# Scoring stage of a two-layer graph kernel: the row numbers of the gathers are made by ScalarE, and GpSimd issues each group's eight gathers in a row

### Which function is being tuned?

```python
q = (node_features @ Wq.T + bq).reshape(N, H, D)
k = (node_features @ Wk.T + bk).reshape(N, H, D)
scores = jnp.sum(q[src] * k[dest], axis=-1) / jnp.sqrt(jnp.float32(D))
scores = scores + attention_mask
```

### What does the change do?

GpSimd no longer copies records. ScalarE makes the row numbers of a whole group with one instruction, eight numbers in each partition, taken from column C_DST of the records. It does so three groups ahead: its step for group g first makes those of group g + 3 and then does the lines of group g. It waits, as GpSimd's copy did, until the gathers that used the same ring slot of `sc_idx` have landed (those of group g - 1). The buffer `sc_idx` now holds one number for each tile, not sixteen. GpSimd waits once a group for the row numbers (`s_idx`, now counted in groups) and once for the product, and then issues the eight gathers in a row. The increment of `s_turn` comes once a group, not once a gather. What is computed is the same.

```diff
--- before.py
+++ after.py
@@ -892,7 +892,7 @@
         ranks = sb("sc_ranks", [P, SG, WC], F32)
         step_of = sb("sc_slot_steps", [PARTS, 2, WC], F32)
         onep = sb("sc_ones", [PARTS, P], F32)
-        idx = sb("sc_idx", [P, RING, SG, R], I32)
+        idx = sb("sc_idx", [P, RING, SG], I32)
         kg = c.vals[:, 0:RING * SG * F].rearrange("p (r x) -> p r x", r=RING)
         prod = c.vals[:, RING * SG * F:(RING + 1) * SG * F]
         dot = sb("sc_dots", [P, SG, H], F32)
@@ -920,24 +920,14 @@
                 pool.memset(c.trail[:, :, :], -BIG).then_inc(s_init, 1)
                 pool.memset(onep[:, :], 1.0).then_inc(s_init, 1)
 
-                def index(g, r, k):
-                    if k == 0:
-                        wait_count(pool, s_k[r], (g - r) * (16 * SG // RING))
-                    pool.tensor_copy(idx[:, r, k, :], c.rec[:, bass.ds(g * SG + k, 1), :].rearrange("p t r -> p (t r)")
-                                     ).then_inc(s_idx, 1)
-
                 def gather(g, r):
+                    pool.wait_ge(s_idx, g + 1)
                     wait_count(pool, s_prod, g - RING + 1)
+                    pool.sem_inc(s_turn, 1)
                     for k in range(SG):
-                        ahead, slot, there = (g, r, True) if k + 1 < SG else group_at(g, r, 1, NS)
-                        if there:
-                            index(ahead, slot, (k + 1) % SG)
-                        pool.wait_ge(s_idx, SG * g + k + 1)
-                        pool.sem_inc(s_turn, 1)
                         pool.indirect_dma_start(kg[:, r, k * F:(k + 1) * F], None, c.k_dram[:, :],
-                                                bass.IndirectOffsetOnAxis(ap=idx[:, r, k, C_DST:C_DST + 1], axis=0)
+                                                bass.IndirectOffsetOnAxis(ap=idx[:, r, k:k + 1], axis=0)
                                                 ).then_inc(s_k[r], 16)
-                index(0, 0, 0)
                 each_group(pool, gather, groups=NS)
 
             @block.vector
@@ -1029,6 +1019,10 @@
 
             @block.scalar
             def _(act):
+                def index(g, r):
+                    wait_count(act, s_k[r], (g - r) * (16 * SG // RING))
+                    act.activation(idx[:, r, :], c.rec[:, bass.ds(g * SG, SG), C_DST], ACT.Copy).then_inc(s_idx, 1)
+
                 def lines(g, r):
                     if r % 2 == 0:
                         return
@@ -1041,7 +1035,12 @@
                         act.wait_ge(s_shift, g - 1)
                     act.activation(c.idt[:, 1:P + 1], psi[:, 0:P], ACT.Copy).then_inc(s_idk, 2)
 
-                each_group(act, lines, rings=2, groups=NS)
+                def step(g, r):
+                    for by, work in ((3, index), (0, lines)):
+                        at, slot, there = group_at(g, r, by, NS)
+                        if there:
+                            work(at, slot)
+                each_group(act, step, lead=3, rings=2, groups=NS)
 
             @block.tensor
             def _(pe):
```

### Where does the old version spend its time?

How to read it: one execution, slowest core, us unless ns; L and a number is a source line. 1 busy time by engine, 2 the same in 40 slices (tenths; PEclk the granted TensorE clock), 3 DMA queues, 4 the chain that set the end, 5 groups by cost and what they waited for, 6 DMA issues and landing times. The chain is left out here.

```text
span 5269.8 us, 92538 instructions
## 1 busy us (share of the span) xinstructions
PE 3144.0 (60%) x23217; PEld 2620.2 (50%) x23218; DVE 2710.9 (51%) x7267; ACT 1162.6 (22%) x2974; POOL 3658.7 (69%) x5014
## 2 busy tenths in 40 slices
PE   6544444444356666666245547777765577777776
PEld 5433333333244444444134436666664467666775
DVE  7655555555354444444742225556556544444445
ACT  0111111110000000000011116666674222222222
POOL 1688888888688888888257776556532577777773
PEclk9766565665676666766555557778787899999998
DMA  2222222221322222222011114444452233333333
GB/s 88 82 71 78 73 79 72 73 78 45 102 70 68 70 69 70 70 70 69 17 36 53 53 61 130 118 121 131 125 131 79 72 76 77 77 77 77 77 77 80
DMA packets 332380, 414.38 MB, mean 79 GB/s; under 512 B 65472, under 2 KB 248698, under 8 KB 331289
## 3 DMA queue, kind: packets, MB, share of 16 engines
q1 hardware_dynamic: 224120, 235.21, 14.8%
q0 software_dynamic: 108192, 178.36, 13.0%
HBM read 258.34 MB, written 155.00 MB: 78 GB/s over the span
## 5 line engine op out<-in xcount | busy, mean ns | idle before, releaser
L1306 POOL DMA_INDIRECT dst_rows_dram<-we_rows,we_idx x832 | 806.7, 970 | 549.3 <-issue 404.7
L1838 POOL DMA_INDIRECT ed_bg<-b_rows_dram,ed_idx x832 | 808.9, 972 | 262.4 <-issue 244.7
L937 POOL DMA_INDIRECT vals<-k_rows_dram,sc_idx x832 | 831.2, 999 | 148.7 <-POOL sc_idx L926 133.8
L689 POOL DMA_INDIRECT records_dram<-rec_out,row_idx x784 | 785.9, 1002 | 209.2 <-POOL rec_out L676 165.0
L1054 PE MATMUL ps_q<-tab 128*128 x1664 | 376.9, 418 | 417.6 <-DVE tab L950 417.4
L1054 PEld LDWEIGHTS ps_q<-tab 128*128 128x128 f32 x1664 | 349.2, 319 | 445.1 <-issue 445.1
L1872 DVE TENSOR_TENSOR vals<-vals,ps_ed_s 128x128 f32 x832 | 239.0, 287 | 389.7 <-PE ps_ed_s L1969 299.6
L982 DVE TENSOR_TENSOR vals<-ps_q,vals 128x1024 f32<-128x1024 f32 x104 | 127.4, 1225 | 600.9 <-DMA vals<-k_rows_dram,sc_idx 600.9
L1351 DVE TENSOR_TENSOR vals<-vals,ps_block_sums 128x128 f32 x1072 | 307.0, 286 | 217.5 <-PE ps_block_sums L1439 60.0
L1429 PE MATMUL ps_v<-value_tab,tab 128*128 x1664 | 373.5, 395 | 73.3 <-issue 71.8
L1948 PE MATMUL ps_z<-ident,ed_bg 128*128 128x128 f32 x832 | 243.7, 293 | 243.7 <-DMA ed_bg<-b_rows_dram,ed_idx 243.1
(11 more groups left out here) (366 smaller groups left out, 7827.6 us busy)
## 6 DMA issues: line engine op xcount, KB each, us to landing
dst_rows_dram<-zero_rows SPq DMA_DIRECT2D x94, 753.0 KB
we_dst_rows<-dst_rows_dram SPq DMA_DIRECT2D x134, 528.0 KB
tab<-lanes_dram SPq DMA_DIRECT2D x104, 256.0 KB, 3.4
ed_lane_rows<-lanes_dram SPq DMA_DIRECT2D x104, 256.0 KB
vals<-k_rows_dram,sc_idx POOLq DMA_INDIRECT x832, 2.6
dst_rows_dram<-we_rows,we_idx POOLq DMA_INDIRECT x832, 2.3
ed_bg<-b_rows_dram,ed_idx POOLq DMA_INDIRECT x832
records_dram<-rec_out,row_idx POOLq DMA_INDIRECT x784
```

Source lines behind the costliest of these rows:

```text
L689: pool.indirect_dma_start(c.rec_rows, bass.IndirectOffsetOnAxis(ap=idx[:, b, j:j + 1], axis=0), out[:, b, j, :], None, bounds_check=SLOTS ...
L937: pool.indirect_dma_start(kg[:, r, k * F:(k + 1) * F], None, c.k_dram[:, :], bass.IndirectOffsetOnAxis(ap=idx[:, r, k, C_DST:C_DST + 1], a ...
L1306: pool.indirect_dma_start(c.d_dram[:, :], bass.IndirectOffsetOnAxis(ap=idx[:, r, k:k + 1], axis=0), rows[:, r, k, :], None).then_inc(s_sen ...
L1838: pool.indirect_dma_start(bg[:, r, k * F:(k + 1) * F], None, c.b_dram[:, :], bass.IndirectOffsetOnAxis(ap=idx[:, r, k:k + 1], axis=0)).the ...
```

### What were the times without the change?

| | us |
|---|---|
| median of 3 runs | 5291.77 |
| lowest and highest of them | 5274.97, 5295.26 |
| the profiled execution | 5271.54 |
| its span, first to last instruction | 5269.8 |
| GpSimd busy | 3658.7 |
| TensorE busy | 3144.0 |
| VectorE busy | 2710.9 |
| ScalarE busy | 1162.6 |

### Did it help?

The edit saved 1.5% of the run time.

The changed kernel takes 5215.0 us, the median of four runs (5186.9 to 5224.8); the kernel before took 5293.5 us on the same occasions. The ratio is 0.985, with an interval of 0.982 to 0.989: 1.5% faster, some 78 us. A second round on another occasion gave 5217.7 against 5292.0 us, ratio 0.987 (0.984 to 0.989). The forecast of 5205 us lies 10 us under the median, and the range held it.

What follows compares the result with a forecast made beforehand. GpSimd's pace was taken to bound scoring, the stage changed. Spacing 58, held copies 18, held gathers 0 and pauses 9 summed to 85 us; off the 5291.8 us median that is 5207, stated as 5205 us, range 5155 to 5250.

Steps and rivals of the forecast that it cites:

- The bound: Scoring goes at GpSimd's pace; VectorE's product waits 600.9 us for gathered rows, in 104 groups out of 104.
- the wait that the prediction said would never decide: ScalarE's row numbers for group g + 3 wait for gathers of g - 1; score lines behind need g, landing later.
- Spacing, 58 us: Scoring's gathers in rows of eight without copies: spacing from 1.33 to 1.26 us, 0.07 x 832 = 58 us saved.
- Held copies, 18 us: Scoring's GpSimd copies take 18 us beyond their undisturbed time; this goes when the copies go.
- Pauses, 9 of 13 us: Eight GpSimd standstills of 1.82 us in scoring cost 13 us; a shorter loop body should remove 9 us.
- Held gathers, no change: Scoring's gathers starting inside certain VectorE instructions run longer; 33 us before and after, range 0 to 61 us.
- The block comparison's part: Scoring: VectorE's 0.56 us comparison as second chance to hold a gather, 0.11 us a group on average.
- Averaging over starts spread evenly: Held gathers in scoring estimated with starts even over 1.26 us: (0.19 + 0.11) x 104 = 31 us.
- The lock rule: GpSimd and VectorE share a port pair, first comer fully blocks the other; by it the sum is some 40 us smaller.
- holding in step with the row: Rival: in scoring both VectorE comparisons hold the next gather every group, 74 us instead of 33; 5248 us, chance 0.10.
- The other rivals: TensorE becomes bound, 5254 us, chance 0.03; pace moves to ScalarE, 5292, 0.04; GpSimd's queue lacks room, 5368, 0.02.
- the slower rival: Rows of eight find no room in GpSimd's queue; spacing 1.50 us as in placing, 5368 us, chance 0.02.

Runs made afterwards that it cites:

- Experiments 3: Changed kernel, but GpSimd makes a group's eight row numbers itself with one 128x8 copy, ScalarE none: 5215.6 us, ratio 0.988 to the kernel before.
- experiment 4: Changed kernel with GpSimd again copying one record ahead of every gather, into a buffer nobody reads: 5282.5 us, ratio 1.000 to the kernel before.
- experiment 2: Changed kernel with VectorE's order changed more, own rank comparison right behind the product: 5206.9 us, ratio 0.986 to the kernel before.

### Why was the prediction right, and where it was not?

**The bound.** Right. Product waits fell by 69.8 us where the stage fell by 71.0; ScalarE's 104 instructions took 0.214 us at the median (197 to 217 ns), against 0.2 assumed, and no gather waited for one. ScalarE itself waited 130 us, 50 times, for the landing of the gathers whose slots it refills, which is the wait that the prediction said would never decide. It did not: ScalarE's score lines still waited for TensorE's transposes behind it, 902 us in 51 times.

```profile
L1024 ACT ACTIVATE sc_idx<-records x104: 197/214/217, 1363.3 to 2434.2; 128x8 int32 x92, 128x8 int32<-128x8 f32 x12
```

**Spacing, 58 us.** Right in mechanism and size. 0.952 + 0.305 = 1.257 us in place of 1.33 is 61 us. Experiments 3 and 4 show both halves: 0.07 us for one copy, 64 us for 832 of them.

**Held copies, 18 us.** They went with the copies; experiment 4 has 16 us of them back.

**Pauses, 9 of 13 us.** All 13 went. The reason given, a shorter loop body, is not shown: experiment 4 has the body's length back and no pauses.

**Held gathers, no change.** This is the term that was mis-sized: 56 us, not 33. The lane comparison's part came near what was worked out, 17 us against 0.19 x 104 = 20. The block comparison's part was put at 0.11 x 104 = 11 us and came to some 39. The step that failed is the one that set this comparison at 6.37 us against a start at 6.30. It left out the small scaling in front of it, which opens the same door 0.15 us earlier, so a start at 6.3 us is not ahead of the instruction but inside the pair. It read the 6.37 us off one group, though in every second group, which has no copy of ids, the comparison comes 0.12 us sooner (3.58 us behind the product's start in place of 3.70 in the trace of before, 3.56 in place of 3.70 to 3.77 now). And it ended the holding with L947, while in every second group L996 and L998 carry it on. Averaging over starts spread evenly was not sound either: the trace of before has the same gather of the group starting inside L950 in 78 of the 104 groups, so holding went in step with the row already. The stage gave 61 + 18 + 13 - 23 = 69 us against 71.0 measured; the forecast's 85 us was 14 us too much, and the profiled pair hid that with 14 us from other stages: that 84.7 stands beside 85 is luck.

**The lock rule.** The Trainium skill, "SBUF — State Buffer", section "Who interferes with whom", says of VectorE's two-port modes that whoever comes first keeps the shared ports for its whole instruction. Half of that is borne out: in experiment 2 comparisons that started 0.47 to 0.62 us into a gather took 0.99 to 0.83 us instead of 0.74. But each of them ended 1.45 to 1.46 us behind the gather's start, as if VectorE were let in 0.72 us after it and not at the gather's end. And one that starts within 0.1 us of a gather's start took 0.74 to 0.81 us, while the gather itself was not held. So the gather did not keep VectorE out for its 0.95 us, and my rejecting the rule as a whole was wrong for the middle of a gather. The rival built on it, holding in step with the row, did occur at one of its two places, L947; its price, 41 us over 33, was nearly twice what came (23).

**The other rivals.** TensorE never made the product wait, ScalarE never made a gather wait, and no gap inside a row grew beyond 0.3 us. The spacing of the placing stage, on which the slower rival drew its price, turned out to be mostly that of its copies and the waits around them: without them that stage too goes at 1.31 us a scatter (1025.9 / 783).

### What carries over to other kernels?

A short instruction between two indirect transfers on GpSimd costs only what it adds over the gap that is there anyway (here 0.37 against 0.30 us), but it is one more thing that VectorE can hold; hand such work to an idle engine, a group at a time. Once GpSimd issues in a regular row, look where each VectorE instruction falls relative to the row's starts, treat instructions that stand back to back as one, and remember that a held gather moves the starts behind it: reordering alone was worth 35 to 42 us here, about half as much as the change itself. And do not let a sum that matches the span stand for its terms: compare the stage's own first and last start.

### What had not been expected of the hardware

- A gather holds VectorE's comparison of 128x1024 too, by some 0.2 us, where that starts in the gather's middle (0.95 against 0.74 us); where both start together neither is held.
- GpSimd's eight pauses of 1.82 us in scoring vanish both with and without copies once the waits and the increments between gathers are gone, at the same number of instructions. Their cause was not tried further.
- The weighting stage, with the same code, took 1214 to 1242 us from its first to its last scatter in nine traces, while the edge stage stayed within 1061 to 1068 us. Why was not tried; it is one part of the scatter of whole runs, and the placing stage, 1168 to 1180 us with the same code, is another.
